# A threshold search whose start bounds carry counts on the usual slope, and whose second step already uses the line

## The chip, the cores and the metric

The kernel runs on one core of one Trainium2 chip. The metric is the device time of one execution in microseconds (us), as the median of several runs. A core has five engines that work through their own queues in order: TensorE (PE; its weight loads are shown as PEld), VectorE (DVE), ScalarE (ACT), GpSimd (POOL) and SyncE (SP), which issues transfers here. They wait for one another by semaphores.

## The reference

Eight images (batch entries) of 512 tokens and 128 features go through two adaptive-norm layers. The first holds an attention that raises the scores of each row's largest keys and a mixture of experts; the second a state-space model (Mamba) and another mixture. What the change touches is the choice of the largest keys, 102 of 512 for each of 8 heads x 512 query rows of an image:

```python
scores = jnp.einsum('bhqd,bhkd->bhqk', q, k) * scale
scores = scores * (1.0 + 0.5 * NORADRENALINE)
top_k = max(1, int(s * 0.2))
top_scores = lax.top_k(scores, top_k)[0]
threshold = top_scores[..., -1:]
emphasis = jnp.where(scores >= threshold, 1.0 + 0.3 * DOPAMINE, 1.0)
scores = scores * emphasis
```

Behind it the scores' column means go through a short convolution, the scores are rescaled and go through a softmax, and the context is projected and added to the image's rows.

## The kernel before

**Two chains.** The program is written out for all eight images. One chain, the attention, prepares an image's queries and keys, searches the thresholds, chooses the keys and runs the softmax; it ends with line 1114, which adds the result to the image's rows. The other chain does the rest of the layers for an image whose attention is done (experts of the first layer, Mamba, experts of the second). The attention of one image runs beside the rest of the image ahead of it.

**The order.** Each piece of work is a Python generator that issues instructions and yields either a planned duration or a signal that it needs. The planner `weave` (line 2049) takes, over all engines, the piece that can start first by these planned durations, and thereby fixes every engine's queue when the program is built. So a piece with other planned durations changes the order of what comes behind it, on every engine. On the chip nothing is reordered: an engine waits at the head of its queue.

**The search.** An image's scores are 32 tiles of 128 rows x 512 keys (8 heads x 4 groups of rows), kept as 16-bit numbers `z_at` that are scaled to a mean square of one per row. `dve_search` (line 749) looks for a threshold per row with 94 to 101 keys at or above it. `tc` holds threshold and count of every row, `lo_tc` the pair that last counted too many, `hi_tc` the pair that last counted too few; `dve_guess` (line 934) sets them and the first threshold, 0.87. There are five rounds. In each one VectorE counts most tiles in line 763 and ScalarE the last 8 or 14 in line 745; the last round is VectorE's alone. Behind the counts VectorE marks the rows outside the window (lines 773 and 775), updates the two bounds (782, 784), and steps the marked rows: in rounds 0 and 1 by the fixed slope of 143 keys per unit (787, 789), in rounds 2 and 3 along the line through the two bounds (793 to 801). Lines 803 and 805 write the new threshold, and the signal `aim` starts the next round on both engines. Behind round 4 line 779 notes the rows that are still outside, `bad`.

**The rare blocks.** `dve_ranks` (861) sums the bad rows of each tile. If there is one in the image, lines 874 to 878 take the bounds for the rows that are over and write all 32 masks again. Line 879 works out each row's rank, which TensorE and VectorE wait for. `dve_choice` (882) then goes through the tiles: TensorE forms the scores again (line 696) and adds a large negative number where the mask is set (826), VectorE takes the eight largest of what is left (897) and picks the threshold by rank (904). If the tile holds a bad row, lines 908 to 916 instead run 13 passes of maximum and replacement over the tile (911, 913) to have its 104 largest. Both blocks are branches on a value that VectorE loads; an image or a tile without a bad row jumps over them.

Of the kernel before, what the change touches and what calls it, by code (L numbers as in the profile page):

```python
# [11 lines left out]
B, S, D = 8, 512, 128  # L12
# [25 lines left out]
GUESS = 0.87  # L38
# [2 lines left out]
ROUNDS = len(SIGNS)  # L41
WIN_LO, WIN_HI = TOPK - 8, TOPK - 1
MIDDLE = (WIN_LO + WIN_HI) / 2.0
FULL = (TOPK + 7) // 8


# [45 lines left out]
def emit(nc, ctx, A, out):  # L92
    sb = lambda name, shape, dt=F32: ctx.enter_context(nc.sbuf_tensor(name, shape, dt))
    ps = lambda name, shape, dt=F32: ctx.enter_context(nc.psum_tensor(name, shape, dt))
    pe, act, dve, pool, sp = nc.tensor, nc.scalar, nc.vector, nc.gpsimd, nc.sync
# [24 lines left out]
    results = nc.dram_tensor("results", (CHUNKS * P, D), F32, kind="Internal").ap()  # L120
    places = sb("places", [P, 8 * FULL])
    EARLY = (("Wq", [P, P]), ("Wk", [P, P]), ("Wv", [P, P]), ("WoA", [P, P]), ("WoB", [P, P]), ("Wo", [P, P]),
# [8 lines left out]
    loaded, late = sig("loaded", len(EARLY) + 1, 16), sig("late", len(LATER), 16, 30.0)  # L131
    built, hot, cleared = sig("built", 18), sig("hot", 8), sig("cleared", 8 * FULL + 2 * E + 7)
    siluc, modp, bop, ready = sig("siluc", 2), sig("modp", 2), sig("bop"), sig("ready", 5)
# [70 lines left out]
    ctx_ = z16[:, CTX:].rearrange("p i t -> p (i t)").bitcast(F32).rearrange("p (a t) -> p a t", a=2)  # L204
    best = [sb(f"best{u}", [P, 8 * FULL]) for u in range(2)]; pick = sb("pick", [P, 8 * FULL])
    general = att.c[0]
# [7 lines left out]
    tc, lo_tc, hi_tc, d_tc = (sb(n, [P, 2, TILES]) for n in ("tc", "lo_tc", "hi_tc", "d_tc"))  # L214
# [142 lines left out]
    def dve_setup():  # L357
        for n in range(8 * FULL):
            cleared.up(dve.memset(places[:, n:n + 1], float(n + 1)))
# [389 lines left out]
    def dve_search(b):  # L749
        v = {n: w[:] for n, w in g_.items()}  # L750
        t, c, tl, cl = tc[:, 0], tc[:, 1], lo_tc[:, 0], lo_tc[:, 1]
        over, under = gi["over"][:, 0], gi["under"][:, 0]
        over2, under2 = (gi[n][:].broadcast_to([P, 2, TILES]) for n in ("over", "under"))
        for k in range(ROUNDS):
            last = k == ROUNDS - 1
            od.settle()
            yield aim.at(b, k)
            dve.wait_ge(*aim.at(b, k))
            for i in range(TILES - SIGNS[k]):
                if k == 0:  # L760
                    yield zed.at(b, i)
                    dve.wait_ge(*zed.at(b, i))
                od.up(dve.tensor_scalar(wmask[:, i, :], z_at[i], tc[:, 0, i:i + 1], None, ALU.is_ge, ALU.add,  # L763
                                        accum_out=tc[:, 1, i:i + 1]))
                yield 0.67
            if SIGNS[k]:
                by_act = tc[:, 1, TILES - SIGNS[k]:]
                yield signed.at(b, sum(SIGNS[:k + 1]) - 1)
                dve.wait_ge(*signed.at(b, sum(SIGNS[:k + 1]) - 1))
                od.up(dve.tensor_scalar(by_act, by_act, -0.5, S / 2.0, ALU.mult, ALU.add))  # L770
                yield 0.26
            od.settle()
            od.up(dve.tensor_scalar(over, c, WIN_HI + 0.5, None, ALU.is_gt))
            yield 0.26
            od.up(dve.tensor_scalar(under, c, WIN_LO - 0.5, None, ALU.is_lt))
            yield 0.22
            od.settle()
            if last:
                counted.up(dve.tensor_tensor(v["bad"], over, under, ALU.max))
                yield 0.21  # L780
                continue
            od.up(dve.copy_predicated(lo_tc[:], over2, tc[:]))
            yield 0.25
            od.up(dve.copy_predicated(hi_tc[:], under2, tc[:]))
            yield 0.25
            if k < 2:
                od.up(dve.tensor_scalar(v["tn"], c, -MIDDLE, SLOPE, ALU.add, ALU.mult)); od.settle()
                yield 0.22
                od.up(dve.tensor_tensor(v["tn"], v["tn"], t, ALU.add)); od.settle()
                yield 0.22  # L790
            else:
                od.settle()
                od.up(dve.tensor_tensor(d_tc[:], lo_tc[:], hi_tc[:], ALU.subtract)); od.settle()
                yield 0.24
                od.up(dve.reciprocal(v["r"], d_tc[:, 1])); od.settle()
                yield 0.24
                od.up(dve.scalar_tensor_tensor(v["r"], cl, -MIDDLE, v["r"], ALU.add, ALU.mult)); od.settle()
                yield 0.22
                od.up(dve.tensor_tensor(v["r"], v["r"], d_tc[:, 0], ALU.mult)); od.settle()
                yield 0.22  # L800
                od.up(dve.tensor_tensor(v["tn"], tl, v["r"], ALU.subtract)); od.settle()
                yield 0.22
            od.up(dve.copy_predicated(t, over, v["tn"])); od.settle()
            yield 0.24
            aim.up(dve.copy_predicated(t, under, v["tn"]))
            yield 0.24
# [49 lines left out]
    def dve_rare(ins, n):  # L856
        ins.then_inc(s_rare, 1)
        dve.wait_ge(s_rare, n)
        return n + 1

    def dve_ranks(b):

        over = gi["over"][:, 0]
        yield tallied.at(b)
        dve.wait_ge(*tallied.at(b))
        od.up(dve.tensor_copy(flagf[:, 0:TILES], sums[0:1, 0:TILES])); od.settle()
        yield 0.19
        od.up(dve.tensor_reduce(flagf[:, TILES:TILES + 1], flagf[:, 0:TILES], AX.X, ALU.add)); od.settle()
        yield 0.19
        od.up(dve.tensor_copy(flag[:], flagf[:])); od.settle()  # L870
        yield 0.70
        rare = dve.value_load(flag[0:1, TILES:TILES + 1], min_val=0, max_val=P * TILES)
        with dve.If(rare > 0):
            n = dve_rare(dve.copy_predicated(tc[:, 0], over, hi_tc[:, 0]), 1)
            n = dve_rare(dve.copy_predicated(tc[:, 1], over, hi_tc[:, 1]), n)
            for i in range(TILES):
                n = dve_rare(dve.tensor_scalar(wmask[:, i, :], z_at[i], tc[:, 0, i:i + 1], None, ALU.is_ge), n)
            dve.sem_clear(s_rare)
        ranked.up(dve.tensor_scalar(g_["rank"][:], tc[:, 1], -1.0, float(TOPK), ALU.mult, ALU.add))  # L879
        yield 0.30  # L880

    def dve_choice(b):
        yield from dve_ranks(b)
        picked = {}
        for i in range(TILES + 3):
# [5 lines left out]
            if i < TILES:  # L891
# [15 lines left out]
                with dve.If(bad > 0):  # L907
                    od.settle()
                    n = dve_rare(dve.tensor_copy(general[:], xbank[i % 3][:]), 1)
                    for r in range(FULL):  # L910
                        n = dve_rare(dve.max(best[u][:, 8 * r:8 * r + 8], general[:]), n)
# [20 lines left out]
                yield 0.67  # L932

    def dve_guess(b):
        for w, n, v in ((lo_tc, 0, -30.0), (lo_tc, 1, float(S)), (hi_tc, 0, 30.0), (hi_tc, 1, 0.0)):
            od.up(dve.memset(w[:, n, :], v))
        aim.up(dve.memset(tc[:, 0, :], GUESS))
        yield 0.3
# [1210 lines left out]
```

## Time and profile before

| | before |
|---|---|
| median of 3 runs | 3255.71 us (3254.84 to 3260.02) |
| the profiled execution, its own time | 3258.22 us |
| span in its profile | 3257.0 us |
| VectorE busy | 2622.8 us, 81% |
| TensorE busy | 2246.6 us, 69% |
| ScalarE busy | 1554.5 us, 48% |
| GpSimd busy | 1230.0 us, 38% |

The span runs from the first to the last instruction of the profiled execution; the 1.2 us that its own time is longer lie around it. The busy shares are means over the whole program; the stages of an image differ, and which wait ends last in one is read there.

### The profile page before, as it was taken

The numbers are of one execution on the slowest core, as the hardware profiler recorded it, in microseconds if no ns is written. First come the engines' busy times: TensorE is split into PE (matmuls) and PEld (weight loads), VectorE is DVE, ScalarE is ACT, GpSimd is POOL, SyncE is SP. The second block draws the span as 40 slices with busy tenths as digits, with TensorE's granted clock in tenths as the row PEclk, the third lists the DMA queues.
The fourth block names the chain that finished last, engine by engine and source line by source line (L and its number), as shares of the span: only waits on it lengthen the run. The fifth ranks groups of instructions, "written<-read, shape, count | busy, mean of one in ns | idle before, by whom it ended". The sixth has DMA issues, their size and how long they took to land.

```text
span 3257.0 us, 34429 instructions
## 1 busy us (share of the span) xinstructions
PE 2246.6 (69%) x8767; PEld 1152.6 (35%) x8767; DVE 2622.8 (81%) x6653; ACT 1554.5 (48%) x3348; POOL 1230.0 (38%) x1118
## 2 busy tenths in 40 slices
PE   4168296866758777777868668586868768658644
PEld 2015132543225432444225422244324433335213
DVE  5974888889889897889889898988989797954482
ACT  3306633664136743577246832467326752634322
POOL 1020063613435144532545144441636134533461
PEclk7578597887869889788979779797979789779757
DMA  3011012232122212223123211223122321313222
GB/s 96 0 29 27 0 46 78 77 78 59 47 71 81 80 52 65 88 63 98 53 77 82 83 49 55 70 71 95 49 71 82 74 76 40 101 36 110 74 68 90
DMA packets 137464, 215.15 MB, mean 66 GB/s; under 512 B 17872, under 2 KB 57440, under 8 KB 134112
## 3 DMA queue, kind: packets, MB, share of 16 engines
q1 hardware_dynamic: 133088, 203.88, 22.3%
q0 software_dynamic: 4096, 8.40, 0.9%
q14 instruction: 209, 1.71, 0.2%
q8 instruction: 71, 1.16, 0.2%
HBM read 190.06 MB, written 22.15 MB: 65 GB/s over the span
## 4 chain that ended last, share of the span: by engine, by line
DVE 40%; PE 27%; issue 16%; ACT 5%; POOL 5%; DMA 3%; DVEq 2%; SPq 1%; POOLq 0%; ACTq 0%
DVE wmask L763 12%; PE ps_att L1014 4%; PE ps_rest L1293 4%; PE ps_rest L1303 3%; DVE best L897 3%; DVE hg L1574 2%; PE ps_att L1025 2%; DVE hfc L1562 2%; PE ps_rest L1519 2%; DVEq L899 2%; DMA qk<-bounce 1%; POOL gat L1602 1%; PE ps_rest L1389 1%; DMA cols<-slots 1%; PE ps_att L842 1%
## 5 line engine op out<-in xcount | busy, mean ns | idle before, releaser
L763 DVE TENSOR_SCALAR_CACHE_REDUCE wmask<-z,tc 128x512 bf16<-128x512 f16 x640 | 439.2, 742 | 24.7 <-ACT z L730 21.8
L1328 ACT ACTIVATE sil<-ps_rest,w_b1T 128x512 f32<-128x512 f32 x256 | 175.6, 687 | 478.3 <-PE ps_rest L1303 448.4
L1363 POOL TENSOR_TENSOR gat<-sil,cbs 128x512 f32<-128x512 f32 x256 | 324.8, 1270 | 159.8 <-PE ps_rest L1293 101.9
L931 POOL TENSOR_SCALAR wmask<-wmask 128x512 bf16<-128x512 bf16 x256 | 161.1, 629 | 429.7 <-DVE wmask L888 419.4
L1014 PE MATMUL ps_att<-z,Vp 128*32 128x128 f32 x2048 | 283.6, 286 | 28.0 <-DVE z L1086 28.0
L1303 PE MATMUL ps_rest<-rest_hT,WF 128*128 128x512 f32 x512 | 286.5, 647 | 2.7 <-ACT sil L1328 2.7
L1615 POOL TENSOR_TENSOR rest_c<-rest_c,hg 128x512 f32<-128x512 f32 x128 | 162.2, 1267 | 327.8 <-DVE hg L1574 327.8
L696 PE MATMUL ps_att<-qk 128*128 128x512 bf16 x512 | 232.6, 475 | 67.1 <-DVE g_rank L879 29.8
L1293 PE MATMUL ps_rest<-gat,WP 128*128 128x512 f32 x512 | 272.9, 616 | 7.3 <-POOL gat L1363 6.7
L1014 PEld LDWEIGHTS ps_att<-z,Vp 128*32 128x32 f32 x2048 | 210.1, 114 | 137.3 <-issue 117.1
L1519 PE MATMUL ps_rest<-hg,ident 128*128 128x512 f32 x256 | 180.3, 794 | 112.1 <-DVE hg L1574 111.5
L1542 ACT ACTIVATE ps_rest<-cols,Aneg 128x512 f32<-128x512 f32 x256 | 175.5, 688 | 165.6 <-DVE hfc L1562 152.7
L1064 DVE CUSTOM_DVE_ANT_0 z<-ps_att,wmask 128x512 f32<-128x512 f32 x256 | 174.8, 683 | 87.2 <-PE ps_att L1002 76.2
L1574 DVE TENSOR_TENSOR hg<-hfc,ccs 128x512 f32<-128x512 f32 x256 | 223.9, 877 | 4.7 <-POOL rest_c L1615 4.6
L1602 POOL TENSOR_TENSOR gat<-cols,cbs 128x512 f32<-128x512 f32 x128 | 185.6, 1450 | 110.5 <-DVE cols L1480 102.6
L465 POOL TENSOR_TENSOR rest_rstd<-rest_vpe,halfs 128x4 f32<-128x4 f32 x40 | 40.7, 1019 | 481.4 <-DVE rest_vpe L453 481.4
L897 DVE MAX8 best<-ps_att 128x8 f32<-128x512 f32 x256 | 177.2, 692 | 53.1 <-PE ps_att L826 44.7
L888 DVE SCALAR_TENSOR_TENSOR wmask<-ps_att,g_v,wmask 128x512 bf16<-128x512 f32 x256 | 192.1, 750 | 24.9 <-DVE pick L904 17.3
L1025 PE MATMUL ps_att<-ident,z 128*128 128x128 f32 x1024 | 174.1, 295 | 32.0 <-ACT z L1052 29.9
L1043 ACT ACTIVATE z<-z,nmx 128x512 f32<-128x512 f32 x256 | 185.0, 723 | 8.6
L1745 PE MATMUL ps_rest<-cols,WF 128*128 128x153 f32 x512 | 133.6, 345 | 67.8 <-DVE gat L1824 33.3
L1602 POOL TENSOR_TENSOR rest_c<-cols,cbs 128x512 f32<-128x512 f32 x128 | 175.3, 1370 | 0.0
(361 smaller groups left out, 5101.7 us busy)
## 6 DMA issues: line engine op xcount, KB each, us to landing
cbs<-spreads SPq DMA_DIRECT2D x128, 256.0 KB, 3.7
ccs<-spreads SPq DMA_DIRECT2D x128, 256.0 KB, 3.4
WF<-in_w SPq DMA_DIRECT2D x64, 256.0 KB, 2.6
WP<-in_w SPq DMA_DIRECT2D x64, 256.0 KB, 2.7
WF<-in_wfc SPq DMA_DIRECT2D x64, 256.0 KB, 2.6
WG<-in_wgate SPq DMA_DIRECT2D x64, 256.0 KB, 3.0
WP<-in_wproj SPq DMA_DIRECT2D x64, 256.0 KB, 3.4
qk<-bounce SPq DMA_DIRECT2D x32, 384.0 KB, 5.5
```

Of the source, the lines that this page charges most:

```text
L696: return pe.matmul(bank[:], qs[:, h, j * P:(j + 1) * P], ks[:, h, :], start=True, stop=stop)
L763: od.up(dve.tensor_scalar(wmask[:, i, :], z_at[i], tc[:, 0, i:i + 1], None, ALU.is_ge, ALU.add, accum_out=tc[:, 1, i:i + 1]))
L888: masked.up(dve.scalar_tensor_tensor(wmask[:, i - 1, :], xbank[(i - 1) % 3][:], g_["v"][:, i - 1:i], wmask[:, i - 1, :], ALU.is_ge, ALU.add))
L897: od.up(dve.max(best[u][:, 0:8], xbank[i % 3][:]))
L1014: mm = pe.matmul(obank[o:o + 32, a * P:(a + 1) * P], Vp[:, kc, h, :], pT[u][:, kc, :], start=kc == 0, stop=kc == NT - 1)
L1025: mm = pe.transpose(in_tiles(tbank)[:, kc, :], prob[n % 2][:, kc * P:(kc + 1) * P], ident[:])
L1293: down0.up(pe.matmul(bk[3][:], W2[e % 2][:, c, :], gat[(n - 3) % 2], start=False, stop=False))
L1303: up0.up(pe.matmul(bk[n % 2][:], W1[e % 2][:, c * P:(c + 1) * P], rest.hT[:], start=True, stop=True))
L1363: weighed0.up(pool.tensor_tensor(gat[m % 2], sil[m % 2], cbs[e % 2][:], ALU.mult))
L1519: summedY.up(pe.matmul(bk[2][:], ident[:], hc[0], start=False, stop=False))
L1574: seen.up(dve.tensor_tensor(hc[k], hs[k], ccs[s % 3][:], ALU.mult))
L1602: inputs.up(pool.tensor_tensor(dBx[2 * k + s % 2], dtx[:, k, :], cbs[s % 4][:], ALU.mult))
```

## The change

Three places. The start bounds at -30 and 30, so far 512 and 0 keys, get the counts of a line that passes 97.5 keys (the window's middle) at the first guess and falls by 100 keys per unit. The fixed slope is used behind round 0 only, so that rounds 1, 2 and 3 step along the line through the bounds. In the first rare block a count that comes from a bound is kept from being negative.

```diff
+FAR = 30.0
+STEEP = 100.0
 FULL = (TOPK + 7) // 8
...
             od.up(dve.copy_predicated(hi_tc[:], under2, tc[:]))
             yield 0.25
-            if k < 2:
+            if k < 1:
                 od.up(dve.tensor_scalar(v["tn"], c, -MIDDLE, SLOPE, ALU.add, ALU.mult)); od.settle()
                 yield 0.22
...
             n = dve_rare(dve.copy_predicated(tc[:, 1], over, hi_tc[:, 1]), n)
+            n = dve_rare(dve.tensor_scalar(tc[:, 1], tc[:, 1], 0.0, None, ALU.max), n)
...
     def dve_guess(b):
-        for w, n, v in ((lo_tc, 0, -30.0), (lo_tc, 1, float(S)), (hi_tc, 0, 30.0), (hi_tc, 1, 0.0)):
+
+        for w, n, v in ((lo_tc, 0, -FAR), (lo_tc, 1, MIDDLE + STEEP * (FAR + GUESS)), (hi_tc, 0, FAR), (hi_tc, 1, MIDDLE - STEEP * (FAR - GUESS))):
             od.up(dve.memset(w[:, n, :], v))
```

The lines of the changed kernel are numbered two higher behind its constants, three higher behind line 875 of before and four higher behind line 934.

What stands in VectorE's queue behind round 1 of image 0, before (`g_tn` is the new threshold, `g_r` and `d_tc` what the line through the bounds needs):

```order
L784 COPY_PREDICATED hi_tc<-gi_under,tc 128x64
L787 TENSOR_SCALAR g_tn<-tc 128x32
L789 TENSOR_TENSOR g_tn<-g_tn,tc 128x32
L803 COPY_PREDICATED tc<-gi_over,g_tn 128x32
L805 COPY_PREDICATED tc<-gi_under,g_tn 128x32
```

And what stands there in the changed kernel:

```order
L786 COPY_PREDICATED hi_tc<-gi_under,tc 128x64
L795 TENSOR_TENSOR d_tc<-lo_tc,hi_tc 128x64
L797 RECIPROCAL g_r<-d_tc 128x32
L799 SCALAR_TENSOR_TENSOR g_r<-lo_tc,g_r 128x32
L801 TENSOR_TENSOR g_r<-g_r,d_tc 128x32
L803 TENSOR_TENSOR g_tn<-lo_tc,g_r 128x32
L805 COPY_PREDICATED tc<-gi_over,g_tn 128x32
L807 COPY_PREDICATED tc<-gi_under,g_tn 128x32
```

Two operations have gone and five have come, each of which reads what the one ahead of it wrote.

What stands in TensorE's queue while image 1 chooses its keys beside the first experts of image 0, before (`wmask` with `minus_big` is the mask product of a tile, `qk` its scores, `WF` and `WP` an expert's two weights, `Qpad` the sum over the chosen keys, `cpart` the experts' shares):

```order
L696 MATMUL ps_att<-qk 128x512
L826 MATMUL ps_att<-wmask,minus_big 128x512
L1303 MATMUL ps_rest<-rest_hT,WF 128x512
L1293 MATMUL ps_rest<-gat,WP 128x512
L1303 MATMUL ps_rest<-rest_hT,WF 128x512
L842 MATMUL ps_att<-wmask,Qpad 64x512
L1145 MATMUL ps_rest<-cpart,onehot 128x512
```

And in the changed kernel:

```order
L698 MATMUL ps_att<-qk 128x512
L1307 MATMUL ps_rest<-rest_hT,WF 128x512
L1297 MATMUL ps_rest<-gat,WP 128x512
L1307 MATMUL ps_rest<-rest_hT,WF 128x512
L828 MATMUL ps_att<-wmask,minus_big 128x512
L844 MATMUL ps_att<-wmask,Qpad 64x512
L1149 MATMUL ps_rest<-cpart,onehot 128x512
```

The tile's mask product has moved from ahead of three expert products to behind them.

## Rows read from the trace of the kernel before

**Rows 1.** The page of before: its span, the engines' busy time, one group of matmuls
```profile
span 3257.0 us, 34429 instructions
PE 2246.6 (69%) x8767; PEld 1152.6 (35%) x8767; DVE 2622.8 (81%) x6653; ACT 1554.5 (48%) x3348; POOL 1230.0 (38%) x1118
...
L1303 PE MATMUL ps_rest<-rest_hT,WF 128*128 128x512 f32 x512 | 286.5, 647 | 2.7 <-ACT sil L1328 2.7
```

**Rows 2.** Stretches between line 1114's additions: length, busy time (count) by engine, granted clock, DMA
```profile
668.23:1066.68 398.45, 277.04 (x1091) 144.54 (x1091) 348.60 (x869) 193.22 (x419) 150.61 (x136) 0.81 0.24 67
1066.68:1425.90 359.22, 275.57 (x1089) 143.60 (x1089) 314.86 (x795) 192.44 (x417) 153.16 (x136) 0.85 0.26 74
1425.90:1789.70 363.80, 270.03 (x1091) 140.19 (x1091) 325.72 (x795) 193.54 (x418) 152.48 (x136) 0.87 0.25 73
1789.70:2184.07 394.37, 278.21 (x1095) 142.92 (x1096) 348.63 (x873) 192.93 (x419) 153.25 (x137) 0.83 0.24 67
2184.07:2550.56 366.49, 277.39 (x1089) 143.30 (x1089) 318.95 (x795) 192.88 (x418) 152.60 (x136) 0.85 0.26 72
2550.56:2896.14 345.58, 262.20 (x1045) 134.17 (x1043) 299.35 (x728) 190.98 (x414) 144.70 (x133) 0.85 0.23 68
```

**Rows 3.** Line 1114: count, shortest, median, longest duration in ns, first and last start
```profile
L1114 DVE TENSOR_TENSOR xr<-xr,ps_att x8: 678/680/689, 312.8 to 2896.1; 128x512 f32<-128x512 f32 x8
```

**Rows 4.** The two lines that open the rare blocks, same columns
```profile
L874 DVE COPY_PREDICATED tc<-gi_over,hi_tc x2: 198/200/201, 803.2 to 1925.2; 128x32 f32<-128x32 int32 x2
L909 DVE COPY att_c<-ps_att x2: 691/691/691, 883.1 to 2028.2; 128x512 f32<-128x512 f32 x2
```

**Rows 5.** VectorE in order of time, images 2 and 5: start, length, line, operation
```profile
803.17 0.20 DVE L874 COPY_PREDICATED tc<-gi_over,hi_tc 128x32 f32<-128x32 int32 x1 [0.78 <-DVE flag L870]
...
817.28 0.18 DVE L879 TENSOR_SCALAR g_rank<-tc 128x32 f32<-128x32 f32 x1
...
883.09 0.69 DVE L909 COPY att_c<-ps_att 128x512 f32<-128x512 f32 x1
...
903.22 0.69 DVE L922 TENSOR_TENSOR att_c<-KT,ps_att 32x512 f32<-32x512 f32 x1
...
1925.19 0.20 DVE L874 COPY_PREDICATED tc<-gi_over,hi_tc 128x32 f32<-128x32 int32 x1 [0.78 <-DVE flag L870]
...
1939.23 0.18 DVE L879 TENSOR_SCALAR g_rank<-tc 128x32 f32<-128x32 f32 x1
...
2028.20 0.69 DVE L909 COPY att_c<-ps_att 128x512 f32<-128x512 f32 x1
...
2048.32 0.75 DVE L888 SCALAR_TENSOR_TENSOR wmask<-ps_att,g_v,wmask 128x512 bf16<-128x512 f32 x1
```

**Rows 6.** Stretches behind and in the blocks, and one of image 3, columns of rows 2
```profile
817.30:850.00 32.70, 29.47 (x79) 9.99 (x79) 28.73 (x74) 7.00 (x11) 16.66 (x20) 0.94 0.14 44
883.00:903.20 20.20, 0.80 (x6) 0.30 (x4) 19.15 (x42) 0.00 (x0) 0.00 (x0) 0.58 0.00 0
903.20:940.00 36.80, 24.40 (x51) 8.29 (x51) 26.56 (x55) 11.85 (x15) 5.26 (x8) 0.69 0.16 43
2048.40:2080.00 31.60, 14.40 (x30) 5.42 (x31) 29.86 (x36) 9.02 (x14) 11.90 (x9) 0.66 0.28 62
1266.00:1303.00 37.00, 22.98 (x51) 7.42 (x51) 29.49 (x54) 14.22 (x18) 8.55 (x11) 0.81 0.17 52
```

**Rows 7.** VectorE behind round 1, then behind round 2, of image 0
```profile
97.03 0.23 DVE L784 COPY_PREDICATED hi_tc<-gi_under,tc 128x64 f32<-128x64 int32 x1
...
97.83 0.20 DVE L805 COPY_PREDICATED tc<-gi_under,g_tn 128x32 f32<-128x32 int32 x1
...
111.18 0.22 DVE L784 COPY_PREDICATED hi_tc<-gi_under,tc 128x64 f32<-128x64 int32 x1
...
112.99 0.20 DVE L805 COPY_PREDICATED tc<-gi_under,g_tn 128x32 f32<-128x32 int32 x1
```

**Rows 8.** Line 797, one step of that chain: shortest, median, longest in ns
```profile
L797 DVE SCALAR_TENSOR_TENSOR g_r<-lo_tc,g_r x16: 181/192/3170, 112.1 to 2661.0; 128x32 f32<-128x32 f32 x16
```

## The prediction

> **What bounds the kernel now.** I read the page first: the span is 3257.0 us and VectorE is busy for 81% of it, more than any other engine [rows 1]. Next, one stretch of the trace per image, cut where line 1114 adds the attention to the image's rows, which happens eight times [rows 3]. Images are counted from 0. The stretches that end with images 3, 4 and 6 last 359.2, 363.8 and 366.5 us, image 7's 345.6, and those of images 2 and 5 last 398.45 and 394.37 [rows 2]. The kernel does the same work for each image, so two images carry something that the others don't. The per-line view names it: the lines that open the two rare blocks, 874 and 909, ran twice each, at 803.2 and 1925.2 us and at 883.1 and 2028.2 us, inside those two stretches [rows 4].
>
> The blocks run when the threshold search leaves a row's count outside its window of 94 to 101 keys. The first rewrites the masks of all 32 tiles, the second finds the 104 largest scores of the tile that holds the bad row. VectorE takes its queue in order, so nothing else of either chain runs on it meanwhile. In order of time the first block lasts from 803.17 to 817.28 and from 1925.19 to 1939.23, 14.1 and 14.0 us; the second from 883.09 to 903.22 and from 2028.20 to 2048.32, 20.1 us each [rows 5]. Together 68.4 us. The other engines don't use the time: in the block at 883 TensorE is busy for 0.80 of 20.2 us, ScalarE and GpSimd for none [rows 6].
>
> **Part 1: does the change remove the blocks?** That hangs on the data, so I followed the five rounds by plain arithmetic on the reference's inputs: scores of a row over their root mean square, rounded to 16 bits, counted and stepped as the code does. With the old rule the rows still outside, over all images, are 15015, 2170, 1015, 31 and at the last count 2, one in image 2 and one in image 5, just where the trace has its blocks. With the new one they are 15015, 2170, 164, 5 and 0. The reason can be read from the code. The old end points (512 keys at -30, none at 30) put a far corner into the line through the two bounds, and a row whose first two thresholds lie on the same side jumps by far too much in round 2; round 1 avoids the line altogether. The new end points give counts of 100 per unit of threshold through the first guess, so a line through one real bound and one end point steps about as SLOPE does, and a row with two real bounds uses them a round earlier. Multiplying every row's scores by a random factor of 1 +- 0.001 left no row outside in six tries. I take all four blocks as gone.
>
> **Part 2: what that is worth.** By VectorE alone 68.4 us. The stretches give the net effect: against the mean of images 3, 4 and 6, 363.2 us, image 2 is 35.3 longer and image 5 31.2, together **66.5 us** [rows 2]. I take this, since it holds what other engines catch up. With the longest or the shortest of the three as the measure it is 59.9 or 74.4. What is late next is what bounds those other images: VectorE's own queue, 315 of 359 us busy in image 3 [rows 2], and TensorE, 29.47 of 32.7 us busy behind the first block [rows 6].
>
> **Part 3: what is added.** Round 1's step grows from two small operations to five in a chain, each waiting for the one ahead. The first of my order pieces shows it. Behind round 1 of image 0 it takes from 97.03 to 98.03 from the second bound's update to the end of the last step, behind round 2, which already has the longer chain, from 111.18 to 113.19 [rows 7]: 1.01 us more, 8.1 us for eight images. Queued behind it are VectorE's own 18 counts of round 2, and ScalarE's 14 wait for the same signal. Bounds: nothing, where the planner puts work of the other chain into the gaps; and one step of such a chain was seen at 3.17 us in place of 0.19 [rows 8], which at one per image makes 8 x 4.0 = 32. A gain is excluded, as three operations are added and none leaves. I take 8.1, since the rows of the same chain with nothing beside it are the nearest. The start values cost nothing: four memsets before, four after. The added clamp stands inside the block that no longer runs.
>
> **Part 4: the order.** The planner's costs for round 1 grow by 0.7 us an image, and from image 1 on it deals out the same work a little differently on every engine. My second order piece shows a typical case: in image 1 three expert products stand ahead of the mask product of a tile instead of behind it. The totals per stretch stay: each image's addition in line 1114 still has the same number of the second chain's VectorE operations ahead of it. I can't sign the effect. Its size I take from images 3, 4 and 6, which have the same work in differing orders and deviate by 3.7 us on average from their mean [rows 2]: for seven replanned images, independently, about +-10 us, centre 0.
>
> **Sum.** The profiled execution took 3258.22 us: 3258.2 - 66.5 + 8.1 = 3199.8. It lies 2.5 above the median of the runs shown, 3255.71, so a median of 3197.
>
> **A rule weighed.** In the block at 883 the granted clock is 0.58, and in the 36.8 us behind it 0.69, for 24.40 us of matmuls; behind the block at 2028 it is 0.66 for 14.40 us. In the same place of image 3 it is 0.81 [rows 6]. So TensorE had idled, and ran part of what followed at the lower of its two levels (1.2 and 2.4 GHz). The Trainium skill says the same (TensorE: Matmul & The Clock Gate, HAM oscillation - how this bites in real kernels): an idle array falls back to the lower clock and pays for it again behind every gap; taken alone, that makes the blocks dearer than their length and the change worth more. Behind the first block the clock was 0.94 [rows 6], so this holds for the long ones only.
>
> **Rivals.**
> *The clock comes back too.* At 0.81 the matmuls behind the long blocks would take 24.4 x (1 - 0.69/0.81) = 3.6 and 14.4 x (1 - 0.66/0.81) = 2.7 us less. With the full 68.4: 3258.2 - 68.4 - 6.3 + 8.1 - 2.5 = 3189. Against it: the stretches, which contain this, show 66.5 and no more.
> *The short blocks are hidden.* TensorE is nearly full behind the first block [rows 6]; if it, not VectorE, bounds that stage, the 28.1 us of the two short blocks return nothing: 3225. Against it: TensorE waits for the ranks that stand behind the block, and the excess of the stretches is over 30 us each.
> *The order costs more than the blocks gave.* Place: the stage in which each tile's mask product is followed by VectorE's maximum. Three expert products put ahead of it delay that maximum by 3 x 0.647 = 1.94 us [rows 1] wherever nothing else is queued. 58.4 us are eaten at 30 of the 224 tiles of seven images; at 34 it is slower by over 0.2%, at 45 the time is 3284. Against it: the products swap places, TensorE's sum is the same, and the next tile gains what this one loses.
> *It doesn't do what it says.* If the chip's scores leave one row outside, one pair of blocks stays: 3197 + 33 = 3230; with two images 3264, slower than before by the longer step.
>
> **How the numbers follow.** Forecast 0.70, clock 0.12, short blocks hidden 0.10, order 0.04, one pair left 0.03, two pairs left 0.01. The range runs from the clock's 3189 less 10 for the order and a little for the shorter baseline, 3176, to the hidden short blocks, 3226, which also covers the forecast with 17 us of longer steps and 10 of order; about 1 in 10 is left out. Faster by over 0.2% (6.5 us, about what a measurement of this kernel can tell from no change) are the first three and one pair left, 0.95; half of the order's case ends within 0.2%, 0.02; the rest, 0.03, is slower.
>
> **What would show it.** Lines 876 and 912 of the changed kernel have no record; the stretches of images 2 and 5 come down to some 360 to 368 us like the others; the step behind round 1 of image 0 takes 2.0 us; the granted clock behind the stage of images 2 and 5 is near 0.81. Any record in those two blocks refutes part 1. Stretches of images 3, 4 and 6 that move by more than 10 us each, in one direction, refute part 4, and with it the size.

## The result, and the profile after

The changed kernel takes 3226.24 us (median of six runs, 3216.95 to 3232.89), the kernel before on the same chip 3254.75 (six runs): a ratio of 0.991, with a 95% interval of 0.9892 to 0.9928. It is faster by 28.5 us, where 58 were forecast (66.5 less 8.1), and its median lies 0.24 us above the top of the range, 3226. The profiled execution took 3232.89 us, the slowest of the six.

The page of after, its span and the engines' busy time:

```profile
span 3231.7 us, 34184 instructions
PE 2248.2 (70%) x8658; PEld 1163.9 (36%) x8767; DVE 2569.1 (79%) x6529; ACT 1554.1 (48%) x3348; POOL 1224.5 (38%) x1118
```

VectorE has 124 operations less than in [rows 1], and 53.7 us less to do (2622.8 to 2569.1). The span fell by only 25.3. (Of TensorE's 8767 matmuls 109 left no record in this trace, so its busy time is a little low here.) Lines 876 and 912, the openings of the two rare blocks in the changed kernel, have no record at all: the blocks are gone, as the arithmetic on the inputs said. The attention is still added eight times (line 1114 of before, as in [rows 3], is line 1118 now):

```profile
L1118 DVE TENSOR_TENSOR xr<-xr,ps_att x8: 679/688/689, 315.6 to 2872.1; 128x512 f32<-128x512 f32 x8
```

The stretches between these additions, images 2 to 7 and the rest behind image 7, with the columns of [rows 2] (length, busy time and count of TensorE, its weight loads, VectorE, ScalarE and GpSimd, the granted clock, DMA):

```profile
671.20:1036.27 365.07, 274.69 (x1075) 144.39 (x1089) 321.54 (x799) 192.57 (x417) 152.66 (x136) 0.86 0.26 73
1036.27:1407.25 370.98, 272.96 (x1078) 142.21 (x1093) 324.00 (x802) 193.06 (x418) 152.44 (x137) 0.85 0.26 71
1407.25:1778.52 371.27, 278.66 (x1078) 144.98 (x1091) 317.63 (x799) 193.22 (x418) 150.89 (x136) 0.83 0.26 71
1778.52:2149.61 371.09, 279.55 (x1081) 144.29 (x1093) 315.59 (x798) 193.98 (x419) 152.19 (x136) 0.84 0.26 71
2149.61:2517.06 367.45, 273.28 (x1079) 146.07 (x1092) 322.35 (x797) 193.04 (x419) 151.32 (x136) 0.87 0.26 72
2517.06:2872.06 355.00, 268.85 (x1028) 136.93 (x1041) 299.37 (x732) 189.49 (x413) 143.72 (x133) 0.84 0.23 66
2872.06:3231.70 359.64, 201.29 (x711) 113.46 (x713) 166.00 (x338) 111.57 (x206) 145.51 (x119) 0.73 0.27 81
```

Beside [rows 2] the stretches of images 2 and 5 are 33.4 and 23.3 us shorter, together 56.7. Those of images 3, 4, 6 and 7, which never had a block, are 11.8, 7.5, 1.0 and 9.4 longer, together 29.6. The start up to image 1's addition is 3.0 longer (668.23 to 671.20) and the rest behind image 7 is 1.2 shorter, so -56.7 + 29.6 + 3.0 - 1.2 = -25.3, the whole difference of the spans. VectorE's own work explains little of the 29.6: over these four images together its busy time grows by 4.5 us (1258.9 to 1263.4). Image by image it goes both ways, with 9.1 more in image 3 (314.86 to 324.00) and 8.1 less in image 4 (325.72 to 317.63), though both stretches are longer. So most of the loss is no added work. It is waiting, in images to which the change adds only three small operations each.

The longer step itself is as forecast. VectorE in order of time, first and last operation behind round 1 of image 0:

```profile
98.60 0.23 DVE L786 COPY_PREDICATED hi_tc<-gi_under,tc 128x64 f32<-128x64 int32 x1
...
100.41 0.20 DVE L807 COPY_PREDICATED tc<-gi_under,g_tn 128x32 f32<-128x32 int32 x1
```

From 98.60 to 100.61 it takes 2.01 us; before it was 1.00 (97.03 to 98.03 in [rows 7]).

### The profile page after: what moved, and what is told of

It is laid out like the page before. It is cut to its first block, busy times and chain, and to the rows that moved or that the text cites. A ratio compares the mean times of both kernels' runs of the same rounds, so it can differ in the third digit from the quotient of the medians.

```text
span 3231.7 us, 34184 instructions
## 1 busy us (share of the span) xinstructions
PE 2248.2 (70%) x8658; PEld 1163.9 (36%) x8767; DVE 2569.1 (79%) x6529; ACT 1554.1 (48%) x3348; POOL 1224.5 (38%) x1118
## 4 chain that ended last, share of the span: by engine, by line
DVE 38%; PE 23%; issue 21%; POOL 6%; ACT 5%; DMA 2%; another core or an unknown queue 2%; DVEq 2%; SPq 1%; POOLq 0%; ACTq 0%
DVE wmask L765 13%; PE ps_att L1018 3%; DVE best L900 3%; PE ps_rest L1297 3%; PE ps_rest L1307 3%; DVE hg L1578 2%; DVE hfc L1566 2%; PE ps_att L1029 2%; POOL gat L1606 2%; DVEq L902 2%; PE ps_rest L1523 1%; PE ps_rest L1393 1%; DMA cols<-slots 1%; ACT wmask L747 1%
## 5 line engine op out<-in xcount | busy, mean ns | idle before, releaser
L1018 PE MATMUL ps_att<-z,Vp 128*32 128x128 f32 x2048 | 290.8, 291 | 42.6 <-DVE z L1090 27.6
L698 PE MATMUL ps_att<-qk 128*128 128x512 bf16 x476 | 211.6, 460 | 47.0 <-DMA qk<-bounce 24.9
L1606 POOL TENSOR_TENSOR gat<-cols,cbs 128x512 f32<-128x512 f32 x128 | 179.0, 1399 | 71.9 <-DVE cols L1484 68.3
L1749 PE MATMUL ps_rest<-cols,WF 128*128 128x153 f32 x512 | 133.9, 346 | 71.4 <-DVE gat L1828 31.6
```

The lines of the kernel that those rows point to most:

```text
L698: return pe.matmul(bank[:], qs[:, h, j * P:(j + 1) * P], ks[:, h, :], start=True, stop=stop)
L1018: mm = pe.matmul(obank[o:o + 32, a * P:(a + 1) * P], Vp[:, kc, h, :], pT[u][:, kc, :], start=kc == 0, stop=kc == NT - 1)
L1606: inputs.up(pool.tensor_tensor(dBx[2 * k + s % 2], dtx[:, k, :], cbs[s % 4][:], ALU.mult))
```

## The experiments

### Blocks, chain and order apart

The change does three things at once: it removes the blocks, it lengthens the chain of round 1's step, and it raises what the planner believes this step to cost, which deals all five queues anew. Four kernels take them apart. They ran on one chip beside the kernel before (3250.92 us there).

**New end points alone.** Before, with the new start values and the clamp only. Round 1 keeps its two operations and its planned cost (`k < 2` stays), so every queue stands in before's order.

```
+FAR = 30.0
+STEEP = 100.0
...
+            n = dve_rare(dve.tensor_scalar(tc[:, 1], tc[:, 1], 0.0, None, ALU.max), n)
...
-        for w, n, v in ((lo_tc, 0, -30.0), (lo_tc, 1, float(S)), (hi_tc, 0, 30.0), (hi_tc, 1, 0.0)):
+        for w, n, v in ((lo_tc, 0, -FAR), (lo_tc, 1, MIDDLE + STEEP * (FAR + GUESS)), (hi_tc, 0, FAR), (hi_tc, 1, MIDDLE - STEEP * (FAR - GUESS))):
```

> The kernel before with the new end points (and the clamp in the block that should not run) and nothing else: round 1 keeps its short step, every queue keeps the order of before. By arithmetic no row stays out, so the rare blocks should have no record. Theory O (the 30 us that are missing went into the order that the planner dealt out anew): the whole 66.5 us come, 3188 us, ratio 0.980. Theory D (debt: behind a stall the images that follow ran shorter in the kernel before, so that about half of a block's length was given back there): about 3220 us, ratio 0.990, with the stretches of images 3 and 4 near 370 us in place of 359 and 364.

**The changed kernel in before's order.** All of the change, with round 1's step planned at before's cost, so that the queues keep their order and the step still has its five operations.

```
-                yield 0.24
+                if k > 1:
+                    yield 0.24
...
-                yield 0.24
+                if k > 1:
+                    yield 0.24
...
-                yield 0.22
+                if k > 1:
+                    yield 0.22
```

> The changed kernel with the planned durations of before in round 1, so that the planner deals out the order of before; the longer chain stays, its eight times three operations included. Theory O: 3188 + 8 = 3196 us, ratio 0.982, 30 us below the changed kernel. Theory D: about 3226 us as the changed kernel. Theory C (the longer chain costs far more than 8 us, since it holds up both engines that count): 15 us or more above the run with the end points alone.

**Before in the changed order.** Before's search and blocks, with round 1's step planned at the changed kernel's cost.

```
-                yield 0.22
+                yield 0.24 if k else 0.22
+                if k:
+                    yield 0.24
+                    yield 0.22
+                    yield 0.22
```

> The kernel before, with its old end points, its short step and its four rare blocks, but with the planned durations of the change in round 1, so that every queue has the order of the changed kernel. Theory O: slower than before by the 30 us, 3285 us, ratio 1.009. Theory D: within 5 us of before, ratio 1.000.

**New end points in the changed order.** The first and the third edit together: no blocks, short step, changed order.

> The new end points, the short step in round 1, and the order of the changed kernel: the changed kernel without the longer chain. Under every theory no rare blocks. If the chain costs its 8 us this takes 3218 us; if it costs nothing, 3226; theory C has it at 3210 or less.

| kernel | blocks | step of round 1 | order | median us | ratio to before, 95% |
|---|---|---|---|---|---|
| before | run | 2 operations | before's | 3250.92 | 1 |
| new end points alone | gone | 2 | before's | 3189.80 | 0.9810 (0.9788 to 0.9832) |
| changed, before's order | gone | 5 | before's | 3198.81 | 0.9836 (0.9814 to 0.9858) |
| before, changed order | run | 2 | changed | 3281.48 | 1.0089 (1.0066 to 1.0111) |
| new end points, changed order | gone | 2 | changed | 3213.47 | 0.9877 (0.9853 to 0.9901) |
| after (beside a before of 3254.75) | gone | 5 | changed | 3226.24 | 0.9910 (0.9892 to 0.9928) |

Differences of these medians:
- the blocks: 3250.92 - 3189.80 = 61.1 us in before's order, 3281.48 - 3213.47 = 68.0 in the changed one;
- the longer chain: 3198.81 - 3189.80 = 9.0, and 3226.24 - 3213.47 = 12.8 in the changed order (two chips; by the ratios 10.7);
- the order: 3281.48 - 3250.92 = 30.6 with the blocks, 3213.47 - 3189.80 = 23.7 without, and 3226.24 - 3198.81 = 27.4 with the longer chain (two chips; by the ratios 24).

Theory O, that the missing time went into the order, had forecast 3188, 3196 and 3285 us for the first three kernels; 3189.80, 3198.81 and 3281.48 came. Theory D (3220, 3226, no change) and theory C (a chain of 15 us or more) are refuted by the same runs. The fourth lies between its forecast of 3218 and C's 3210. Taken one by one the terms give -61 + 9 + 24 = -28, and -28.5 was measured. The blocks cost 7 us more in the changed order than in before's; with intervals of some 8 us either way that can't be told from nothing. The order is the part that went wrong.

Stretches of the new end points alone, images 2 to 7 and the rest, same columns:

```profile
671.50:1032.50 361.00, 271.37 (x1091) 142.98 (x1091) 316.23 (x796) 192.86 (x419) 150.40 (x136) 0.86 0.26 73
1032.50:1390.70 358.20, 275.19 (x1089) 143.55 (x1089) 316.32 (x796) 191.97 (x417) 153.44 (x136) 0.86 0.26 74
1390.70:1759.80 369.10, 276.50 (x1091) 142.54 (x1091) 324.79 (x795) 192.91 (x418) 152.47 (x136) 0.86 0.25 72
1759.80:2119.70 359.90, 276.46 (x1092) 143.11 (x1093) 317.58 (x799) 192.33 (x418) 153.18 (x137) 0.86 0.27 74
2119.70:2485.10 365.40, 282.10 (x1092) 146.40 (x1092) 318.07 (x795) 193.42 (x418) 152.04 (x136) 0.84 0.26 73
2485.10:2827.90 342.80, 261.63 (x1045) 134.30 (x1043) 296.26 (x728) 190.87 (x414) 144.52 (x133) 0.86 0.23 68
2827.90:3187.50 359.60, 202.04 (x713) 113.50 (x713) 166.01 (x338) 111.46 (x206) 145.30 (x119) 0.73 0.26 81
```

And of the new end points in the changed order, images 2 to 7:

```profile
659.70:1025.50 365.80, 277.23 (x1089) 144.47 (x1089) 321.59 (x795) 192.51 (x417) 152.07 (x136) 0.85 0.26 72
1025.50:1396.50 371.00, 281.27 (x1095) 148.03 (x1096) 322.13 (x799) 193.35 (x419) 153.87 (x137) 0.83 0.25 71
1396.50:1762.70 366.20, 273.70 (x1090) 140.27 (x1090) 318.53 (x796) 192.80 (x418) 150.93 (x136) 0.86 0.26 72
1762.70:2134.30 371.60, 282.72 (x1096) 143.94 (x1094) 316.78 (x794) 193.61 (x419) 151.91 (x136) 0.83 0.25 71
2134.30:2504.50 370.20, 281.29 (x1092) 145.81 (x1092) 319.17 (x795) 192.99 (x418) 150.75 (x136) 0.84 0.26 72
2504.50:2852.10 347.60, 263.23 (x1041) 133.51 (x1041) 298.90 (x728) 189.11 (x413) 143.69 (x133) 0.87 0.23 67
```

The two kernels run the same instructions in two orders. Over images 2 to 7 the second needs 36.0 us more (the six lengths add up to 2192.4 and 2156.4), five of the six stretches being longer. VectorE's busy time grows by 7.9 (1897.1 less 1889.3) and TensorE's by 16.2. The second kernel is 11.8 us ahead when image 2 begins (659.7 to 671.5). That leaves 24.7 with the rest behind image 7 (360.1 and 359.6), the difference of the spans, 3212.2 and 3187.5. So the order does not move a fixed delay. It loses in most images, and even wins in the first ones.

Where VectorE loses the time can be read. Over images 2 to 7 it stands idle for 267.1 us in before's order and 295.3 in the changed one (length less busy time), 28.2 more. Of these, 22.6 are in waits of over 4 us. There are two such waits in before's order, 10.9 us together:

```profile
2151.30 0.17 DVE L772 TENSOR_SCALAR tc<-tc 128x8 f32<-128x8 f32 x1 [5.36 <-ACT wmask L747]
...
2516.78 0.17 DVE L772 TENSOR_SCALAR tc<-tc 128x8 f32<-128x8 f32 x1 [5.49 <-ACT wmask L747]
```

In the changed order there are six, 33.5 us together, five of them here and the sixth, of 9.74 us at 2134.30, further below (start, length, operation, and in brackets the idle time ahead and what ended it):

```profile
1427.31 0.17 DVE L772 TENSOR_SCALAR tc<-tc 128x8 f32<-128x8 f32 x1 [5.57 <-ACT wmask L747]
...
1667.16 0.69 DVE L1071 CUSTOM_DVE_ANT_0 z<-ps_att,wmask 128x512 f32<-128x512 f32 x1 [4.36 <-PE ps_att L1009]
...
1793.87 0.17 DVE L772 TENSOR_SCALAR tc<-tc 128x8 f32<-128x8 f32 x1 [5.40 <-ACT wmask L747]
...
2163.47 0.38 DVE L1831 SCALAR_TENSOR_TENSOR hg<-ps_rest,w_bgT,hfc 128x153 f32<-128x153 f32 x1 [4.29 <-ACT hfc L1790]
...
2534.02 0.38 DVE L1831 SCALAR_TENSOR_TENSOR hg<-ps_rest,w_bgT,hfc 128x153 f32<-128x153 f32 x1 [4.10 <-ACT hfc L1790]
```

Two waits for ScalarE's counts (line 772) stand in both orders, in other images. The other four, for the scores in the softmax (line 1071), for the projection and twice for ScalarE in the second mixture of experts (line 1831), come to 22.5 us. After has four of the same four kinds as well, 4.36, 9.12, 4.24 and 4.48 us, and before has none of over 4 us of them between its additions of images 1 and 7. That is where VectorE loses time; that each of these waits costs its whole length is not shown.

The images with blocks in before's search under the changed order, 2 and 5:

```profile
661.20:1056.10 394.90, 277.84 (x1089) 144.20 (x1089) 353.62 (x870) 192.45 (x417) 152.74 (x136) 0.83 0.24 67
...
1794.50:2199.30 404.80, 283.86 (x1097) 144.74 (x1095) 348.00 (x868) 194.06 (x419) 152.31 (x136) 0.80 0.24 66
```

Against the same images without blocks above (365.8 and 371.6) they are 29.1 and 33.2 us longer, 62.3 together. By before's order it is 37.5 and 34.5 (398.45 and 394.37 in [rows 2] against 361.0 and 359.9), 72.0. So neither order makes the blocks a small matter.

### Is it the direction or the luck of the order?

Two explanations were open: that a larger planned cost pushes the order in one bad direction, or that any new order is worse than before's. Four more kernels keep the instructions of the new end points alone and change only the planned cost of round 1's step in each image: 0.28, 0.64, 1.44 and 2.44 us instead of 0.44 (the changed kernel has 1.14). In the diff x is 0.06, 0.42, 1.22 and 2.22.

```
-                yield 0.22
+                yield x if k else 0.22
```

> The run with the end points alone, whose round 1 is planned at 0.44 us, with 0.28 us planned in its place: the same instructions in another order on every engine. Theory P (the order of before is a picked one, and any other draw costs some 15 to 30 us): 3205 to 3220 us. Theory L (a lottery around it): anywhere within 10 us of 3190, lower as likely as higher. Theory M (the longer the step is planned, the worse): a little below 3190.

> The same with 0.64 us planned for the step of round 1. Theory P: 3205 to 3220 us. Theory L: 3180 to 3200. Theory M: between 3190 and the 3213 of the changed order without the chain, about 3197.

> The same with 1.44 us planned. Theory P: 3205 to 3220 us. Theory L: 3180 to 3200. Theory M: above 3213, about 3223.

> The same with 2.44 us planned, more than the 2.0 us that the longer chain takes on the chip and more than twice what the change plans. Theory P: 3205 to 3220 us. Theory L: 3180 to 3200. Theory M: 3240 us or more.

Measured beside a before of 3253.93 us, in order of the planned cost, with the two kernels from above:

| planned, us | 0.28 | 0.44 (before's) | 0.64 | 1.14 (the change's) | 1.44 | 2.44 |
|---|---|---|---|---|---|---|
| median us | 3189.28 | 3189.80 | 3212.43 | 3213.47 | 3201.95 | 3224.13 |
| ratio to before | 0.9806 | 0.9810 | 0.9883 | 0.9877 | 0.9843 | 0.9919 |

Six orders of the same work spread over 35 us, 1.1% of the time. None of the three theories holds with its numbers: M's 3197 for 0.64, 3223 for 1.44 and 3240 or more for 2.44 didn't come, P fails at 0.28 and by 3 to 4 us at 1.44 and 2.44, and L fails at 0.64 and 2.44 and by 2 us at 1.44. That a larger planned cost is worse on the whole is not excluded: only 1.44 stands out of line, 10.5 us below 0.64 on the same chip, and the intervals of these two overlap (0.9818 to 0.9867 and 0.9853 to 0.9914). Not every new order is worse: 0.28 moves work too and equals before's. But none is better. Before's order stands with the best of six, and the mean of the other five is 3208.3, 18.5 above it. A prediction for "some other order" from this sample would have been +18 with a spread of some 13, not 0 with 10. Why before's order is at the good end isn't shown by these runs.

### A place that looked like the cause

In the changed order of the new end points the projection of image 5 waits for the queries of the next image. TensorE and VectorE in order of time, with the idle time ahead and what ended it in brackets:

```profile
2128.90 2.08 PE L1102 MATMUL ps_att<-z,w_WoA 128*128 128x512 f32 x2 [6.61 <-DMA qk<-bounce]
...
2134.30 0.69 DVE L1121 TENSOR_TENSOR xr<-xr,ps_att 128x512 f32<-128x512 f32 x1 [9.74 <-PE ps_att L1108]
```

Nothing in the projection needs that DMA. TensorE's queue has the waits for the next image's operands (in `pe_refills`, lines 1938 to 1941 of before) ahead of the projection, which it reaches only behind them, and the addition that ends the image waits 9.74 us. This is a mechanism with a place, and it was tested: the two waits (on `stacked` and on `qread`) move from the head of the refill to the one instruction in `pe_refill` that needs them, in both orders.

```
     def pe_refills():
         for b in every:
             yield stacked.at(b, 10)
-            pe.wait_ge(*stacked.at(b, 10))
             yield qread.all(b)
-            pe.wait_ge(*qread.all(b))
             yield from pe_refill(b)
...
+            if i == 0:
+                pe.wait_ge(*stacked.at(b, 10))
+                pe.wait_ge(*qread.all(b))
             raw.up(pe_raw(i, att.bank[i % 3], True))
```

> The run with the end points alone (order of before), with one wait moved: TensorE waits for the next image's stacked queries and keys right ahead of their first product, and no longer where the planner happened to put that wait, which can be ahead of the projection of the image in hand. Every queue keeps its instructions in the same order. Theory W (this wait, at the head of TensorE's queue, is what a bad order costs): little to gain here, 3185 us against 3190, since the step from the last softmax tile to line 1114 is 5 us in four of seven images already and 6 to 10 in three. Rival N (the wait covers time that is lost elsewhere anyway): 3190.

> The same move in the order of the changed kernel with the end points alone (3213 us). There line 1114 waits 9.7 us in image 5 behind a projection that stood behind the transfer. Theory W: most of the 24 us of the order go, 3195 us. A part of it: the 7 us of image 5 and 2 of images 3 and 4, 3204. Rival N: 3213.

Beside a before of 3257.32 us the kernel in before's order took 3187.13 (0.979, 0.9765 to 0.9815) and that in the changed order 3209.00 (0.9848, 0.9819 to 0.9877). VectorE's waits for the projection (total, times, longest), in the changed order without and with the moved waits:

```profile
DVE xr L1121 <- PE ps_att L1108: 17.6, 5, 9.7
```

```profile
DVE xr L1124 <- PE ps_att L1111: 9.2, 4, 2.8
```

The wait halves and its 9.7 us case is gone; image 5's stretch is 7.4 us shorter (371.6 to 364.2). What the whole kernel gains is not clear: 4.5 us by the medians of two chips (3213.47 to 3209.00), 9 by the ratios, whose intervals overlap (0.9853 to 0.9901 and 0.9819 to 0.9877). The execution in this trace is the slowest of its four (3217.01). Side by side on one chip the two orders with moved waits are still 21.9 us apart (23.7 without the move), where theory W expected 10. So the wait was real, and as far as four runs of each kernel tell, most of the order's price is elsewhere. Nor is such a wait a sure sign of a bad order: the kernel planned at 0.28 us has one of 9.0 us ahead of image 1's addition, at 667.3, and is as fast as before's order.

### A planner whose total is stale

The planner weighs the attention chain by the work done so far over a constant total, 467.5 us (`weave`, line 2097 of before). The pieces' planned costs of before add up to just that. To see whether the better start allows a whole round less, one kernel made from the changed one searches in four rounds, with a slope and end points chosen for that. It left the constant as it was, and 3112 to 3148 us was expected of it. The next one sets the constant to the new sum, 443.06.

```
-SIGNS = (8, 14, 14, 14, 0)
-SLOPE = 1.0 / 143.0
+SIGNS = (8, 14, 14, 0)
+SLOPE = 1.0 / 130.0
...
-STEEP = 100.0
+STEEP = 140.0
```

The second has this beside it:

```
-           (467.5, 1.25, (("pe", pe_choices()), ("act", act_choices()), ("dve", dve_choices()), ("pool", pool_choices()),
+           (443.06, 1.25, (("pe", pe_choices()), ("act", act_choices()), ("dve", dve_choices()), ("pool", pool_choices()),
```

> The changed kernel with one round fewer (8, 14, 14 and 0 tiles by ScalarE) and the end points' line at 140 keys and the first slope at 130 keys per unit, with which arithmetic leaves one row outside, in image 2. A round of 18 counts by VectorE at 0.67 us and its step of 2 us less in eight images: -112; one pair of rare blocks: +34. From the changed kernel's 3226 that is 3148 us, and the order is dealt out anew once more, which on the runs so far is worth between -36 and 0 of that: 3112 to 3148.

> The kernel of four rounds (3545 us) with one number of the planner brought up to date: the attention chain's planned work per image, from 467.5, which is what its pieces sum to before, to the 443.06 us that they sum to with a round less. With the old number the planner takes this chain for further behind than it is, a little more with each image, and lets it run ahead; the other chain stood alone for 479 us at the end in place of 357. Theory B (that number): the 400 us that the order cost go, 3112 to 3148 us, with a tail near 357 us. Rival R (fewer rounds break the interleaving by themselves): it stays above 3400 us.

With the old constant it took 3545.52 us (before 3257.32; 1.0886, 1.0857 to 1.0914), with the right one 3138.21 (before 3254.20; 0.963, 0.9606 to 0.9653). The pages, first with the old constant, then with the right one:

```profile
span 3547.9 us, 33927 instructions
PE 2276.5 (64%) x8767; PEld 1152.6 (32%) x8767; DVE 2474.6 (70%) x6220; ACT 1709.7 (48%) x3310; POOL 1224.5 (35%) x1118
```

```profile
span 3144.7 us, 33769 instructions
PE 2237.0 (71%) x8767; PEld 1158.1 (37%) x8767; DVE 2479.8 (79%) x6220; ACT 1478.6 (47%) x3124; POOL 1227.6 (39%) x1118
```

The rest behind the last addition of the attention, in the same order (columns as above):

```profile
3064.20:3547.90 483.70, 263.56 (x792) 132.54 (x791) 258.24 (x438) 146.38 (x253) 216.92 (x172) 0.68 0.26 80
```

```profile
2779.00:3144.70 365.70, 207.69 (x720) 115.89 (x718) 168.68 (x343) 112.34 (x206) 146.53 (x120) 0.72 0.26 79
```

VectorE's waits of the softmax for the scores (total, times, longest), in the same order:

```profile
DVE z L1068 <- PE ps_att L1006: 364.4, 158, 9.8
```

```profile
DVE z L1068 <- PE ps_att L1006: 74.8, 66, 3.5
```

And the opening of the first rare block with the right constant (columns of [rows 3]):

```profile
L876 DVE COPY_PREDICATED tc<-gi_over,hi_tc x1: 1296/1296/1296, 768.9 to 768.9; 128x32 f32<-128x32 int32 x1
```

VectorE has the same 6220 operations and nearly the same busy time in both (2474.6 and 2479.8), and the kernels are 407 us apart. With a total that is too large the attention looks further behind than it is at each choice, and more of the other chain is left over at its end: 483.7 us against 365.7. Of the 403 us between the two spans these 118 are the smaller part; the other 285 stand ahead of the attention's last addition (at 3064.2 against 2779.0). VectorE and TensorE wait for each other there: the softmax for its scores 364.4 us in 158 waits against 74.8 in 66, and TensorE's line 1523, in Mamba, for VectorE's line 1578 365.5 us in 85 waits against 99.2 in 39. Most of it stands in the plan: when the kernel is built, the planner's own clock ends at 3443.6 us with the old total and at 3148.7 with the new one, 295 of the 407 us. By the planned costs before ends at 3195.3 and after at 3200.7, so of the 24 to 31 us of the change's order the plan shows 5.4. The version with the right total is the fastest of this study: 3.7% under before and some 2.7% under after (0.963 over 0.991 is 0.972), although one pair of the rare blocks runs in it, in image 2.

The changed kernel's own planned costs add up to 468.2, 0.7 over its constant. Whether that small excess takes part in its 24 to 31 us was not tried in a run and stays open. Against it: the rest behind image 7, which grew by 118 us under the stale total, is 359.64 us in after and 359.60 with the new end points alone. For it: of the six orders above the two fast ones are those whose sums, 467.3 and 467.5, don't exceed the constant, and the four with 467.7, 468.2, 468.5 and 469.5 are 12 to 35 us slower, though not in that order.

## Why the prediction was right or wrong, point by point

**What bounds the kernel** held in part. VectorE's queue takes 315 to 324 us of 365 to 371 in images 2 to 6, and taking work out of it shortens the kernel. But it stands idle for the other 43 to 56 us of an image, and that is the part which the order changes.

**Part 1, the blocks go,** held: no record in either block. Arithmetic on the inputs also named the pair of blocks of the four-round search.

**Part 2, what they are worth,** held: 66.5 forecast, 61.1 and 68.0 measured in the two orders. With it falls the rival of the hidden short blocks, which would have left 38. The forecast that images 2 and 5 come down to some 360 to 368 us held in image 2 (365.1) and not in image 5 (371.1), which the new order lengthens too.

**Part 3, the longer chain,** held: 8.1 forecast, 9.0 measured in before's order and 11 to 13 in the changed one; the 1.01 us that one step grows by was exact (1.00 to 2.01).

**Part 4, the order,** is the step that failed. It was put at 0 with 10 us either way, and it cost 24 to 31. Four things were wrong in it. The size came from how far images 3, 4 and 6 of one kernel deviate from their mean, which tells how one order differs from image to image and not how two orders differ. The seven images were taken as independent; in fact images 3, 4, 6 and 7 all grew, so that the deviations added up instead of cancelling. The centre of 0 supposes that before's order is an average one, while it is at the good end of the six that were run. And the totals per stretch did not stay: at the additions of images 3 and 4 the changed order has four more of the second chain's VectorE operations ahead (682 against 678 and 933 against 929), one group of normalisations. The sum with the order's measured term is 3258.2 - 66.5 + 8.1 + 24 to 31 - 2.5 = 3221 to 3228, which holds the 3226 that came. That 3226 is also the top of the stated range is luck: the range reaches there for hidden short blocks, or for 17 us of longer steps beside 10 of order, and neither happened.

**The rival of a costly order** had the right part and the wrong place. It priced the order by the maximum behind a delayed mask product and gave it 0.04 at a point where it eats the whole gain. VectorE's waits of that maximum (total, times, longest), in before's order and in the changed one of the new end points:

```profile
DVE best L900 <- PE ps_att L828: 46.0, 54, 1.8
```

```profile
DVE best L904 <- PE ps_att L832: 46.3, 56, 2.5
```

They are nearly the same. The time is lost in the four long waits shown above instead, of which only the one for the projection was taken away in a run.

**The check for part 4** was too mild: it asked that images 3, 4 and 6 each move by over 10 us in one direction. They moved by 11.8, 7.5 and 1.0, which it would have let pass, while their sum with image 7 took half of the gain. A sum over the images would have been the right check.

**The clock** came back in one of the two images. The long block of image 2 stands ahead of the third of the image's four runs of line 922, and its row in [rows 6], like that of image 3, starts about there; the block of image 5 belongs to the last tile of its image, and its row starts where line 888 has marked that tile's keys. The same places without a block (columns of [rows 6]), first that of image 2, in after and with the new end points alone:

```profile
874.40:911.20 36.80, 23.30 (x51) 7.40 (x51) 30.09 (x48) 14.22 (x18) 8.91 (x10) 0.80 0.18 52
```

```profile
872.00:908.80 36.80, 20.53 (x53) 7.24 (x51) 29.35 (x60) 11.72 (x15) 5.25 (x8) 0.83 0.16 52
```

Then that of image 5: in image 3 of before, in image 5 of after, and in image 5 with the new end points alone:

```profile
1284.00:1315.60 31.60, 16.85 (x35) 5.72 (x34) 25.50 (x30) 12.96 (x16) 8.33 (x6) 0.66 0.30 87
```

```profile
2004.50:2036.10 31.60, 16.34 (x29) 5.73 (x29) 27.19 (x35) 9.77 (x14) 12.71 (x10) 0.52 0.40 105
```

```profile
1984.20:2015.80 31.60, 13.13 (x29) 4.91 (x30) 29.60 (x36) 12.05 (x16) 11.52 (x9) 0.68 0.46 119
```

Image 2 had 0.69 behind its block and has 0.80 and 0.83 there without it, as forecast, and TensorE's busy time falls from 24.40 us to 23.30 and 20.53, by 1.1 and 3.9 where the rival had 3.6. Image 5 had 0.66 behind its block, and the same place without one has 0.66, 0.52 and 0.68. So the 0.81 of image 3, read at image 2's place, was no measure for image 5, and the rival's 2.7 us there have no ground. Its whole price isn't in the time either: it needs 74.7 us for blocks and clock, and the blocks gave 61.1 and 68.0.

## What to carry to other kernels

Where queues are dealt out by a planner, an edit that changes a planned cost is two edits, one of the work and one of the order of everything; run them apart, the work in the old order and the old work in the new order, before judging either. Price a new order by the spread between orders of the same work (35 us between six orders here, 23 of them for 0.2 us more of planned cost), not by the spread within one, and don't centre it on 0 unless other orders have been run. When an edit changes the sum of planned costs, set every constant that stands for that sum anew: here a total 5.5% too large cost 407 us.

## What the runs showed of the hardware that was not expected

A low granted clock behind a gap belongs to that gap only where the same place without the gap has a higher one. Behind the long block of image 2, in which TensorE was busy for 0.80 of 20.2 us, the clock was 0.69, and at the same place without a block 0.80 and 0.83. Behind the last tile of an image it was 0.52 to 0.68 in three places with no block at all, with TensorE busy for 13 to 17 of 31.6 us; in the rest behind image 7, with 201 of 360 us, it was 0.73, while the whole stretches of images 2 to 7 had 0.83 to 0.87. The Trainium skill (TensorE: Matmul & The Clock Gate, HAM oscillation - how this bites in real kernels) says that an array that waits between bursts falls back to the lower clock. The traces agree with it, both behind the block of image 2 (0.69 against 0.80) and behind the last tile, where the waits of the stage do it with no block.

The price of an order can stand in a few waits. Over images 2 to 7 two orders of the same instructions differ by 36.0 us of length, of which VectorE's own busy time, the longest of any engine, explains 7.9. The other 28.2 are idle time of VectorE, and 22.6 of them are in waits of over 4 us, six in place of two.
